# Moving the second norm, the routing and the scatters of an attention round 23 slots later in the program's order

**Profile.** One profiled execution on the slowest core, in us unless ns is written; L12 is line 12 of the kernel. 1 busy time (PEld: TensorE's weight loads), 2 busy tenths in 40 slices (PEclk: granted clock), 3 DMA queues, 4 the chain that ended last, 5 costly groups with the idle time before them and its releaser, 6 DMA issues.

```text
span 2145.3 us, 29241 instructions
## 1 busy us (share of the span) xinstructions
PE 1895.4 (88%) x9518; PEld 1250.3 (58%) x9518; DVE 1345.4 (63%) x2824; ACT 1126.8 (53%) x1956; POOL 945.4 (44%) x1119
## 2 busy tenths in 40 slices
PE   5999899989999998999899989998998596677786
PEld 3665576556556665665566557655664395444444
DVE  5556856685667567656765685668556144788743
ACT  1455555555545555555555555555546253788831
POOL 3332435254515443344435343525441344777525
PEclk8999999999999999999999999999999698787888
DMA  1000000000000000000000000000003575111141
GB/s 49 1 1 6 1 6 13 8 1 8 13 6 4 10 8 6 3 11 9 5 5 12 11 1 6 13 3 1 8 11 86 167 216 154 52 56 57 50 116 53
DMA packets 85295, 66.70 MB, mean 31 GB/s; under 512 B 11710, under 2 KB 77007, under 8 KB 85146
## 3 DMA queue, kind: packets, MB, share of 16 engines
q1 hardware_dynamic: 66874, 38.13, 6.4%
q0 software_dynamic: 11072, 23.16, 3.4%
q10 hardware_dynamic: 7200, 3.54, 0.6%
HBM read 36.20 MB, written 29.12 MB: 30 GB/s over the span
## 4 chain that ended last, share of the span: by engine, by line
PE 63%; DVE 15%; POOL 10%; issue 6%; SPq 2%; ACT 2%; DMA 1%; POOLq 0%; DVEq 0%; ACTq 0%
PE ring L1044 10%; PE acc L1084 10%; PE ring L1067 8%; POOL yg L709 6%; PE ring L1071 5%; PE ring L1072 5%; PE ring L1073 5%; DVE negmax L1512 5%; PE ring L1047 3%; DVE rot_a L1503 2%; DVE rot_b L1504 2%; PE misc L982 2%; PE misc L989 1%; SPq L535 1%; POOL xs L718 1%
## 5 line engine op out<-in xcount | busy, mean ns | idle before, releaser
L1512 DVE TENSOR_REDUCE negmax<-ring 128x1 f32<-128x512 f32 x1024 | 693.9, 687 | 445.6 <-PE ring L1044 248.3
L785 ACT ACTIVATE probs<-ring 128x512 f32<-128x512 f32 x1024 | 604.0, 597 | 607.3 <-PE ring L1073 408.7
L1044 PE MATMUL ring<-kmask,qrep 96*128 96x512 f32 x1024 | 457.6, 447 | 72.5 <-DVE negmax L1512 70.5
L1067 PE MATMUL ring<-qrep,kmask 128*128 128x512 f32 x1024 | 416.1, 407 | 10.5 <-ACT probs L785 8.8
L1044 PEld LDWEIGHTS ring<-kmask,qrep 96*128 96x128 f32 x1024 | 195.0, 190 | 281.7 <-DVE negmax L1512 154.8
L612 POOL TENSOR_TENSOR pool_spare<-neghalf 128x1 f32<-128x1 f32 x64 | 12.4, 194 | 583.8 <-ACT krep L778 581.5
L658 POOL TENSOR_TENSOR rot_a<-rot_a,rot_b 128x512 f32<-128x512 f32 x128 | 163.7, 1279 | 214.0 <-DVE rot_b L1504 213.5
L1084 PE MATMUL acc<-probs,vext 128*9 128x512 f32 x2048 | 249.4, 605 | 0.0
L1067 PEld LDWEIGHTS ring<-qrep,kmask 128*128 128x128 f32 x1024 | 195.1, 191 | 66.3 <-ACT qrep L794 14.8
L663 POOL TENSOR_TENSOR u_lo<-rot_a,u_hi 128x512 fp32r<-128x512 f32 x128 | 165.7, 1295 | 99.0 <-ACT u_hi L790 99.0
L1047 PE MATMUL ring<-pos_hi,u_hi 128*128 128x512 f32 x512 | 206.5, 403 | 0.0
(11 more groups left out here) (309 smaller groups left out, 2759.8 us busy)
## 6 DMA issues: line engine op xcount, KB each, us to landing
ys<-y_tm SPq DMA_DIRECT2D x40, 256.0 KB, 2.7
zin<-xs SPq DMA_DIRECT2D x120, 64.0 KB, 2.1
zin<-xs SPq DMA_DIRECT2D x48, 65.0 KB, 1.8
zin<-xs ACTq DMA_DIRECT2D x40, 64.0 KB, 2.3
xs<-zeros SPq DMA_DIRECT2D x33, 64.0 KB
zin<-xs SPq DMA_DIRECT2D x16, 130.0 KB, 2.1
x_in<-in_x SPq DMA_DIRECT2D x8, 256.0 KB, 2.7
xs<-xk,slots POOLq DMA_INDIRECT x128, 2.3
```

The costliest lines, as they stand in the source:

```text
L785: act.activation(probs[:, i % NPROB, :], ring2[:, i % 2, :], ACT.Exp, scale=float(HD) ** -0.5).then_inc(ring2_free, 1)
L1044: ins = pe.matmul(ring1[:, r % 2, :], qrep[0:96, g % 3, t * P:(t + 1) * P], kmask[0:96, HG * (g % 3) + h, :], start=True, stop=not rel(g))
L1067: ins = pe.matmul(ring2[:, r % 2, :], kmask[:, HG * (g % 3) + h, at_keys], qrep[:, g % 3, :], start=True, stop=not rel(g))
L1512: dve.tensor_reduce(negmax[:, g % 2, t, h:h + 1], ring1[:, r % 2, :], AX.X, ALU.max, negate=True).then_inc(ring1_free, 1)
```

**Timings so far.**

| | before |
|---|---|
| time, median of 3 | 2145.91 us (2145.09 to 2156.08) |
| profiled execution | 2147.14 us, its span 2145.3 us |
| mean granted TensorE clock | 0.952 |
| PE (TensorE) busy | 1895.4 us (88%) |
| DVE (VectorE) busy | 1345.4 us (63%) |
| ACT (ScalarE) busy | 1126.8 us (53%) |
| POOL (GpSimd) busy | 945.4 us (44%) |

**Computes.**

```python
def _L0_ffn_ref(src, ...):                  # src is the normed input
    x = _layernorm(src, ln1_g, ln1_b)
    ...
    att = jax.nn.softmax((ac + bd) * scale, axis=-1)         # bd: the relative term
    attn_out = einsum('bhij,bjhd->bihd', att, v) @ wo
    src = src + attn_out
    x2 = _layernorm(src, ln2_g, ln2_b)                       # the second norm
    sel = jax.nn.sigmoid(x2 @ sel_w)                         # the routing
    scores, idx = jax.lax.top_k(sel, K)
    gate = (one_hot(idx, E) * scores[..., None]).sum(-2)
    h = jax.nn.relu(einsum('bsd,edh->bseh', x2, keys))
    moe_out = einsum('bseh,ehd,bse->bsd', h, values, gate)
    return src + moe_out

xn = _layernorm(x)
x = x + _L0_attn_ref(xn, ...) + _L0_ffn_ref(xn, ...)
xn = _layernorm(x)
x = x + _L1_attn_ref(xn, ...) + _L1_ffn_ref(xn, ...)
```

**Patch.** In every round but the last, the steps from ln2_stats to scatter get a new origin: e = b + 16 * GROUPS - 25 = b + 103 in place of r = b + 80, b being the round's first slot. The second norm begins at b + 131 (before b + 108), the selection product is at b + 141.5 (b + 118), the top-4 steps are at b + 143 to 151 (b + 120 to 128), the gated rows at b + 147 to 162 (b + 124 to 139), the rows at b + 154 to 156 (b + 133 to 135), and the scatters at b + 163 to 223 (b + 142 to 202). The next round's first group begins its probabilities at b + 128. Inside the group of steps a few distances change by a slot or two. In the last round nothing changes. The steps' own instructions are the same.

```diff
         put(r + 25, "onT", it, 0)
         put(r + 27, "out", it, 0)
+        last = it == rounds - 1
+
+        e = r if last else b + 16 * GROUPS - 25
         for n in range(3):
-            put(r + 28 + n, "ln2_stats", it, n)
+            put(e + 28 + n, "ln2_stats", it, n)
         for n in range(2):
-            put(r + 32 + n, "ln2_scale", it, n)
-        put(r + 36, "x2T", it)
-        put(r + 38, "sel", it)
+            put(e + 32 + n, "ln2_scale", it, n)
+        put(e + (36 if last else 37), "x2T", it)
+        put(e + (38 if last else 38.5), "sel", it)
         for n, slot in enumerate((40, 42, 43, 45, 46, 47, 48)):
-            put(r + slot, "top4", it, n)
-        last = it == rounds - 1
+            put(e + slot, "top4", it, n)
         for n in range(TT * TOPK):
-            put(r + 44 + (n / 2 if last else n), "gated", it, n)
-        put(r + (48.5 if last else 51), "rank", it)
+            put(e + 44 + (n / 2 if last else n), "gated", it, n)
+        put(e + (48.5 if last else 50), "rank", it)
         for n in range(3):
-            put(r + (49, 50, 50.5)[n] if last else r + 53 + n, "rows", it, n)
+            put(e + (49, 50, 50.5)[n] if last else e + 51 + n, "rows", it, n)
         for n in range(TT * TOPK):
-            put(r + 51 + n if last else r + 62 + 4 * n, "scatter", it, n)
+            put(e + 51 + n if last else e + 60 + 4 * n, "scatter", it, n)
```

**Predicted.** TensorE bounds most of a round, VectorE the plain groups' end; 4.7 us of rest, 6 with hidden ends, a third staying, leaves about 3.9 us in each of seven rounds, 27 in all: 2119 us, 8 in 10 between 2106 and 2136.

**After the run.** Run time went down by 0.91%.

| | before | changed |
|---|---|---|
| time, median | 2149.32 us (2145.09 to 2156.08, 5 runs) | 2130.67 us (2127.43 to 2131.81, 5 runs) |
| span of the profiled execution | 2145.3 us | 2130.0 us |

The ratio is 0.9909, with a 95% interval of 0.9885 to 0.9932: 18.65 us less, faster by 0.9%.

What follows compares the result with a forecast made beforehand.

Steps and rivals of the forecast that it cites:

- TensorE bounds most of a round, VectorE the plain groups at its end: Attention rounds: TensorE sets the pace over most of a round, VectorE where the plain groups end it.
- The gain is TensorE's rest between 434 and 472: Second norm and routing stretches: TensorE's 2.85 + 1.81 = 4.7 us rest goes, 6 with hidden ends; a third stays, leaving 3.9.
- Each stall hides 0.15 us under modelled ends: Same stretches: matmul ends are modelled, so each of about ten stalls hides about 0.15 us more, making 6 us.
- The moved matmuls cost at the new place what they cost at the old: Next round's first relative groups, TensorE-bound: transposes and selection products cost as before; a few tenths of new stalls later.
- VectorE has room at the new place: Where the next round's first relative groups give probabilities: about 16 of 33 us free for some 11 us of VectorE work.
- the feared in-order waits: New place: in-order TensorE waits for GpSimd's two products and the running counts, part of 3 us new rest per round.
- The way to slower: New place: TensorE's in-order waits and VectorE's long operations delaying maxima add 3 us a round, 2160 us; slower 0.04.
- Scatters may run later: Scatters at the new place run later but have most of a round before their buffer is wanted again.

**Why the prediction was right, and which term was mis-sized.**

The kernel took 2130.67 us against 2149.32, 0.9% less. **The cause is VectorE's load.** In the 16 slots from b + 110 to b + 126 (b is the round's first slot), the end of a round, measured between one small ScalarE copy of each group and the next, VectorE was busy 21.66 of 25.00 us, because the norm and the routing stood between the maxima and the rotations of two coming relative groups, and TensorE, whose two score buffers are freed by the maxima, waited. The change took that interval to 21.22 us, and the two intervals behind it, which took the work in, grew by 0.75 and 0.70 us. When 12.3 us of idle VectorE work were put back there, as much as the moved norm and choice had, with nothing else undone, the kernel took 2147.68 us, 0.9991 of before. Of the 3.78 us that left the interval this brought back 2.40; the other 1.38 are about what the moved steps now cost elsewhere (1.16 us), so that the load alone is left as the gain. That last division is worked out from the intervals; no run moved TensorE's part by itself.

Point by point:

- *TensorE bounds most of a round, VectorE the plain groups at its end.* Right. In the interval of 26.23 us two groups later, where VectorE's busy time went from 14.04 to 21.20 us, TensorE had no rest before or after (with the change it took 26.93 us). The Trainium skill's page Perfetto Trace Analysis, section Optimization Strategy, says that where the most-contended engine changes over time, interleaving the regimes may help beside tuning each; the trace agrees: the same VectorE instructions, moved from the one regime into the other, gave 2.62 us a round.
- *The gain is TensorE's rest between 434 and 472, 4.7 us, or 6 with what modelled ends hide, of which a third stays.* **This term was mis-sized.** Two thirds of the visible rest stayed: 4.81 us in ten stalls became 3.27 us in five. 0.99 us of it is at the head of the stretch, at two score tiles whose maxima stand behind a residual sum and a rotation that did not move (0.59 and 0.78 us before, 0.60 and 0.39 after); the first of them should have been taken out of the sum from the start. And once the other waits for the maxima had gone, TensorE came sooner to probability tiles whose buffer ScalarE had not freed, because ScalarE, in order, stood 2.49 and 1.29 us in front of copies that waited for GpSimd's sum of a rotation: two waits of 0.85 and 0.86 us where there had been one of 0.45. With these copies a slot later both waits were gone, and between TensorE's own matmuls the stretch took 1.35 us less, 0.27 before slot b + 126, where a wait for the maxima took over, and 1.08 behind it; the rest of the round lost 0.48. With VectorE's rotation products cut to a quarter the crowded interval fell from 21.22 to 19.68 us. So what stayed is in part the place of the copies and in part the rotations and the maxima beside them; 2.62 us a round was the gain, not 3.9.
- *Each stall hides 0.15 us under modelled ends.* Too little by this count. In rounds at the full clock the same matmuls, from slot b + 94 to b + 174, showed 1.17 us less idle time and 1.47 us less busy time, with four stalls fewer. That the 1.47 us are all hidden ends of stalls is not shown.
- *The moved matmuls cost at the new place what they cost at the old, and new stalls are a few tenths.* Nearly. The two intervals at the new place grew by 0.75 and 0.70 us, with 12 matmuls of the transposes and the selection product moved into the first of them. The 0.75 us are a balance: with the routing alone moved this interval fell by 1.12 us, and the norm, the transposes and the selection product then added 1.87. The 0.70 us came whole with the gated rows, ranks and scatters. There is one new stall of 0.46 us: the transposes of the maxima wait in the ring of the misc buffer for ScalarE's sigmoid. That stall is the measured part of the feared in-order waits; those for GpSimd's products and for the counts did not come.
- *VectorE has room at the new place.* Right. In the interval of 26.9 us VectorE's busy time was 15.56 us with the gated rows, ranks and scatters alone moved and 21.45 with the choice of experts there too, and its length was 26.94 both times. The room ends somewhere above: 12.3 us of idle work added in the interval ahead of it, up to 27.27 busy of 32.40 us, lengthened that one by 1.21 us, 1.0 us a round with small changes elsewhere, against 2.5 us at the old place.
- *The way to slower, 3 us of new rest a round, 2160 us.* It did not come, and the two numbers do not fit: seven times 3 us on 2145.91 is 2167.
- *Scatters may run later.* Right: with gated rows, ranks and scatters alone moved the kernel took 2151.72 us, 1.0004 of before. They neither gain nor lose.
- The gain divides into 1.73 us a round for the routing and 0.89 for the norm with its transposes and selection product (with the routing alone moved the kernel took 2132.65 us).

Left open: from the last group's copy to the end, the profiled executions took 490.3 us before and 494.5 us after; in the other kernels 490.4 to 495.1. No moved step has its slot there, and the medians (18.65 us apart) fit the attention's own difference (19.5 us); what makes this part vary was not followed up.

**What to carry to other kernels.**

Where two engines take turns as the limit, move the shared in-order work of the second into the first one's stretch, and price it as the limiting engine's stalls in the old stretch, less those whose releaser the moved work does not delay, and less what the next link of the chain will then hold up. A marker that runs once per stage, such as one small copy, turns two traces into a table in which 0.1 us can be read, far finer than the times. Take it on the engine that is the limit: the copy used here stood behind a waiting one, and with that one moved it came 2 us earlier while TensorE's work did not, which hid a gain of 1.35 us. And slack beside a saturated engine has an end: 5.9 us more on VectorE, up to 80% of an interval, cost nothing, while 12.3 us put into another, up to 84%, cost 0.08 us for each, against 0.20 us at the crowded place.

**What the runs showed of the hardware.**

The interval of a round's slots 94 to 110 took either 26.6 or about 28.2 us, in the same kernel and execution. In the longer ones TensorE's granted clock was 0.94 on average. Such a window of the changed kernel in the second round and a short one without a fall in the third, and then 4 us inside the former:

```profile
409.77:437.81 28.04, 24.48 (x119) 14.27 (x118) 17.47 (x29) 13.97 (x25) 6.66 (x8) 0.94 0.00 1
611.40:638.01 26.61, 23.06 (x119) 13.79 (x118) 17.38 (x29) 13.96 (x26) 6.67 (x8) 1.00 0.00 1
```

```profile
417.00:421.00 4.00, 4.00 (x21) 1.01 (x21) 1.04 (x3) 1.20 (x2) 0.00 (x0) 0.70 0.00 0
```

Before the fall TensorE had waited for a maximum that followed the projection copies; the same wait stands in the third round, where the clock did not fall (timeline of TensorE, second round and third):

```profile
415.85 0.69 PE L1046 MATMUL ring<-kmask,qrep 96*128 96x512 f32 x1 [1.84 <-DVE negmax L1514]
416.34 0.63 PE L1069 MATMUL ring<-qrep,kmask 128*128 128x512 f32 x1
```

```profile
617.49 0.50 PE L1046 MATMUL ring<-kmask,qrep 96*128 96x512 f32 x1 [1.84 <-DVE negmax L1514]
617.82 0.40 PE L1069 MATMUL ring<-qrep,kmask 128*128 128x512 f32 x1
```

A matmul of 512 columns shows 0.63 us instead of 0.40, and the fall costs some 1.6 us a round: the clock is at the lower of its two levels, 1.2 in place of 2.4 GHz, for a few us. It happened in 5 of the 7 rounds before and after (one of them an interval later before, as in the two kernels with a part of the steps moved), in 1 to 5 of them in the other kernels. The Trainium skill, TensorE: Matmul & The Clock Gate, section "Part 1: The HAM clock gate", says that activity releases the throttle and that the moment of a change varies from run to run; the trace agrees that the same wait ends in a fall in some rounds and not in others. In the second round the fall came right behind a stall of 1.84 us in a stage that is otherwise busy. For the reading of a change: seven rounds with or without a fall are up to 11 us, more than half of the gain here, so the intervals were compared at the full clock.
